# One-hot tables of an edge sort: four columns per compare in place of one

### Which function is being tuned?

```python
att = (q[dst] * key_e).sum(-1) * rel_pri[etype] / sqrt_dk
seg = dst * r + etype
m = jax.ops.segment_max(att, seg, num_segments=s)
ex = jnp.exp(att - m[seg])
den = jax.ops.segment_sum(ex, seg, num_segments=s)
alpha = ex / den[seg]
hmsg = jax.ops.segment_sum(alpha[..., None] * val_e, seg, num_segments=s)
```

### Which lines change?

Each compare of one column (a tensor-scalar instruction, whose scalar is a per-partition float32 value) gives way to a compare of four columns (a tensor-tensor instruction, both operands read by broadcast). The ring of tables in `sort_count` grows from 8 to 16 columns, and the waits of TensorE count sets of four in place of columns. In `sort_view` a third column of the table (the source) is turned too, into a new tile.

```diff
 class EdgeList:
+        self.source = sb("source", [P, self.windows], I32) if kinds > 1 else self.index
...
 def sort_count(nc, st, stage, lst, tl):
-        RING = 8
+        RING, SET = 16, 4
...
-                for c in range(C):
+                for c in range(0, C, SET):
                     if c >= RING:
-                        dve.wait_ge(counted, c - RING + 1)
-                    nc.vector.tensor_scalar(low_hot[:, c % RING, :], tl.iota[:, 0:P], tl.payload[:, c, 1:2], None, ALU.is_equal).then_inc(low_ready, 1)
-                    nc.vector.tensor_scalar(high_hot[:, c % RING, :], tl.iota[:, 0:lst.high], tl.high_col[:, c:c + 1], None, ALU.is_equal).then_inc(high_ready, 1)
+                        dve.wait_ge(counted, c - RING + SET)
+                    at = c % RING
+                    nc.vector.tensor_tensor(low_hot[:, at:at + SET, :], tl.iota[:, 0:P].unsqueeze(1).to_broadcast([P, SET, P]),
+                                            tl.payload[:, c:c + SET, 1:2].to_broadcast([P, SET, P]), ALU.is_equal).then_inc(low_ready, 1)
+                    nc.vector.tensor_tensor(high_hot[:, at:at + SET, :], tl.iota[:, 0:lst.high].unsqueeze(1).to_broadcast([P, SET, lst.high]),
+                                            tl.high_col[:, c:c + SET].unsqueeze(2).to_broadcast([P, SET, lst.high]), ALU.is_equal).then_inc(high_ready, 1)
...
-                    pe.wait_ge(low_ready, c + 1)
-                    pe.wait_ge(high_ready, c + 1)
+                    pe.wait_ge(low_ready, c // SET + 1)
+                    pe.wait_ge(high_ready, c // SET + 1)
...
 def sort_place(nc, st, stage, lst, tl):
-                        pe.wait_ge(low_ready, c + 1)
-                        pe.wait_ge(high_ready, c + 1)
+                        pe.wait_ge(low_ready, g + 1)
+                        pe.wait_ge(high_ready, g + 1)
...
                 def spread(g):
-                    for k in range(GROUP):
-                        c = g * GROUP + k
-                        if c >= HOTS:
-                            dve.wait_ge(found, c - HOTS + 1)
-                            dve.wait_ge(chosen, c - HOTS + 1)
-                        nc.vector.tensor_scalar(low_hot[:, c % HOTS, :], tl.iota[:, 0:P], tl.payload[:, c, 1:2], None, ALU.is_equal).then_inc(low_ready, 1)
-                        nc.vector.tensor_scalar(high_hot[:, c % HOTS, :], tl.iota[:, 0:H], tl.high_col[:, c:c + 1], None, ALU.is_equal).then_inc(high_ready, 1)
+                    c = g * GROUP
+                    if c >= HOTS:
+                        dve.wait_ge(found, c - HOTS + GROUP)
+                        dve.wait_ge(chosen, c - HOTS + GROUP)
+                    at = c % HOTS
+                    nc.vector.tensor_tensor(low_hot[:, at:at + GROUP, :], tl.iota[:, 0:P].unsqueeze(1).to_broadcast([P, GROUP, P]),
+                                            tl.payload[:, c:c + GROUP, 1:2].to_broadcast([P, GROUP, P]), ALU.is_equal).then_inc(low_ready, 1)
+                    nc.vector.tensor_tensor(high_hot[:, at:at + GROUP, :], tl.iota[:, 0:H].unsqueeze(1).to_broadcast([P, GROUP, H]),
+                                            tl.high_col[:, c:c + GROUP].unsqueeze(2).to_broadcast([P, GROUP, H]), ALU.is_equal).then_inc(high_ready, 1)
...
 def sort_view(nc, st, stage, lst):
-        turned = ps("turned", [P, 2, RUN])
+        turned = ps("turned", [P, 3, RUN])
+        views = [(1, lst.low), (3, lst.index)] + ([(0, lst.source)] if lst.kinds > 1 else [])
...
-                for n, f in enumerate((1, 3)):
+                for n, (f, to) in enumerate(views):
...
-                for n, to in enumerate((lst.low, lst.index)):
+                for n, (f, to) in enumerate(views):
...
-                dve.wait_ge(copied, 2)
+                dve.wait_ge(copied, len(views))
```

More of the change, by code:

```diff
@@ L1268, in _ @@
                         dve.wait_ge(found, c + 1)
-                        dve.wait_ge(high_ready, c + 1)
+                        dve.wait_ge(high_ready, g + 1)
                         if c >= 2:
```

### Where does the old version spend its time?

The page is one execution under the profiler, slowest core; times in us unless marked ns, Lnnn a source line. Parts: engine busy times, 40 slices in busy tenths (PEclk is TensorE's granted clock), DMA queues, the critical chain, the costliest instruction groups (busy, mean ns, idle before and its releaser), DMA issues. The chain is left out here.

```text
span 13227.1 us, 120299 instructions
## 1 busy us (share of the span) xinstructions
PE 8254.8 (62%) x30001; PEld 5192.9 (39%) x30001; DVE 7996.2 (60%) x18687; ACT 3662.7 (28%) x7804; POOL 4104.1 (31%) x3463
## 2 busy tenths in 40 slices
PE   0355545682959696888636699247715775607758
PEld 0233334352849575764315566112211232301127
DVE  0566666693321421254566631899989988899952
ACT  0011100031002001201000013059907983309951
POOL 0688888365025103401737600000000003300025
PEclk9999999996959786899766689679958987859978
DMA  9222222111517662504423300111111114211126
GB/s 383 29 0 0 0 0 0 5 38 26 172 53 235 169 170 96 180 10 189 128 71 95 85 10 10 47 49 51 42 54 49 50 38 127 73 53 51 52 90 201
DMA packets 770351, 1051.98 MB, mean 80 GB/s; under 512 B 249147, under 2 KB 565045, under 8 KB 759018
## 3 DMA queue, kind: packets, MB, share of 16 engines
q1 hardware_dynamic: 482514, 697.13, 16.6%
q0 software_dynamic: 287440, 350.13, 12.1%
HBM read 772.97 MB, written 273.99 MB: 79 GB/s over the span
## 5 line engine op out<-in xcount | busy, mean ns | idle before, releaser
L771 POOL DMA_INDIRECT edge_counts<-build_merged,build_cell x672 | 1048.2, 1560 | 217.3 <-issue 156.7
L1839 POOL COPY l_2s_total<-l_2s_e 128x512 f32<-128x512 f32 (+1 forms) x7 | 4.3, 620 | 3339.6 <-DVE l_2s_e L1910 3339.6
L358 POOL IOTA f_gate_ranks<- 128x8 int32 (+2 forms) x4 | 0.6, 138 | 2632.7 <-SPq L346 1264.9
L799 PE MATMUL build_sums<-build_addend,build_same 128*128 128x2 f32 x1344 | 394.3, 363 | 506.0 <-DVE build_same L874 506.0
L1820 PE MATMUL l_0s_acc<-l_0s_e,nodes_b 128*65 128x512 f32 (+1 forms) x1400 | 621.4, 579 | 136.9 <-DVE l_0s_e L1910 118.1
L1820 PE MATMUL l_1s_acc<-l_1s_e,nodes_b 128*65 128x512 f32 (+1 forms) x1400 | 622.0, 579 | 135.9 <-DVE l_1s_e L1910 116.9
L771 POOL DMA_INDIRECT edge_weights<-build_merged,build_cell x416 | 651.7, 1567 | 133.9 <-issue 129.3
L2991 PEld LDWEIGHTS f_experts_pre<-_experts_rows_transposed,f_experts_w_first 128*128 128x128 f32 x2880 | 685.8, 328 | 12.6 <-issue 6.6
L1820 PE MATMUL f3as_acc<-f3as_e,nodes_b 128*5 128x512 f32 (+1 forms) x1400 | 597.1, 558 | 146.4 <-DVE f3as_e L1910 127.4
L2991 PE MATMUL f_experts_pre<-_experts_rows_transposed,f_experts_w_first 128*128 128x128 f32 x2880 | 683.3, 392 | 6.4 <-DMA f_experts_b_first<-in_L_ffn_b,f_experts_index_first 6.4
L792 PE MATMUL build_keyrow<-identity,build_keycol 128*128 128x128 f32 x672 | 317.8, 473 | 582.0 <-DVE build_keycol L860 579.5
(11 more groups left out here) (650 smaller groups left out, 21107.4 us busy)
## 6 DMA issues: line engine op xcount, KB each, us to landing
edge_counts<-clear_fill SPq DMA_DIRECT2D x20, 4002.5 KB, 88.7
edge_weights<-clear_fill SPq DMA_DIRECT2D x10, 4002.5 KB, 91.5
l_sum_block_in<-edge_counts SPq DMA_DIRECT2D x25, 1600.0 KB, 8.3
edge_mask<-l_sum_block_out SPq DMA_DIRECT2D x50, 800.0 KB, 6.6
l_sum_masked_in<-edge_counts SPq DMA_DIRECT2D x25, 1600.0 KB
l_sum_block_in<-edge_weights SPq DMA_DIRECT2D x25, 1600.0 KB, 15.1
l_0s_count_in<-edge_counts SPq DMA_DIRECT2D x150, 256.0 KB, 2.6
l_1s_count_in<-edge_counts SPq DMA_DIRECT2D x150, 256.0 KB, 2.6
```

The lines of the kernel that those rows point to most:

```text
L771: pool.indirect_dma_start(out=table, out_offset=bass.IndirectOffsetOnAxis(ap=cell[g][:, k, n:n + 1], axis=0), in_=merged[g][:, k, n:n + 1] ...
L799: nc.tensor.matmul(sums[g][:, 0:2], same[g][:, k, :], addend[:, k, :], start=True, stop=True).then_inc(sum_ready[g], 1)
```

### How fast was the old version?

| what | value |
|---|---|
| median of 3 runs | 13251.08 us (13244.81 to 13257.82) |
| profiled execution | 13228.65 us, its span 13227.1 us |
| mean granted TensorE clock | 0.847 |
| VectorE busy in the span | 7996.2 us (60%) |
| GpSimd busy in the span | 4104.1 us (31%) |
| TensorE matmuls busy in the span | 8254.8 us (62%) |
| count, first compare to last matmul | 2518.5 to 2662.0 us |
| placing, first matmul to the end of the last scatter seen | 2669.2 to 3232.5 us |
| read back of the sorted table issued | 3259.1 us |

### What happened to the run time?

Run time stayed within half a per cent, up by 0.29%.

The kernel takes 13290.2 us (median of ten runs, 13278.57 to 13297.07), against 13251.08 us before (ten runs, 13238.92 to 13257.82). The ratio is 1.0029 with an interval from 1.0019 to 1.0039: 39 us slower. The profiled execution took a span of 13276.7 us at a granted clock of 0.847, as before.

The account below looks back on a forecast made before the run. The prediction took VectorE to bound the count and GpSimd's scatters the placing, one after the other; 11 (count) + 38 (scatters) + 1 (third view) = 50 us, so 13301 us, 0.4% slower, range 13262 to 13335 us.

Parts of the forecast that it names:

- the count gets longer, by 11 us: In the count, two wide compares take 1.47 to 1.5 us per four columns against 1.38: 10 to 12 us more.
- VectorE's time in the placing is hidden: In the placing, GpSimd's scatters go on after VectorE has stopped, so VectorE's own saving or loss doesn't set the end.
- compares with two SBUF inputs hold up the scatters, by 38 us: In the placing, scatters starting inside a wide compare wait for its rest less 0.15 us: 31 to about 70 us, 38 taken.
- the case that the two neighbours hold as one: In the placing, both wide compares of a group hold scatters as one: up to 0.7 us per group, about 70 us.
- today's short compares leave the scatters alone: In the placing before the change, the short compares leave each scatter at 0.96 us busy.
- the third transposed view adds about 1 us: In `sort_view`, turning a third column of the table adds about 1 us.
- The way to the other side: Scatters not held, wide compares under 1 us per four columns: count some 40 us shorter, about 13211 us; chance of faster 0.05.

### Why was the prediction right in its direction and near in size?

The prediction added up 50 us (11 for the count, 38 for the scatters, 1 for the third view); 39 were measured, with an interval from 25 to 52. The direction and both causes were right. The size came near partly by luck: the term of the count was 3 us too small, and that of the scatters 13 us too large.

The main cause of the 39 us is the form of the compare. A tensor-tensor of this kind is slower per column on VectorE than the tensor-scalars it replaces, which makes the count 13.9 us longer. And with both inputs in SBUF a wide one holds up GpSimd's scatters, which set the end of the placing: 25.2 us.

**That the count gets longer, by 11 us: right, and 3 us too small.** The count is VectorE alone. The prediction took 1.47 to 1.5 us for two wide compares against 1.38 for eight short ones; they take 1.503 against 1.375, over 104 sets 13.3 us, and the last products end 0.5 us later. With the wide compares in the count alone, the kernel took 15.6 us more (interval from 1.3 us faster to 24 slower, by its ratio of 0.9999 to 1.0018), and each set took 1.504 us. The same tensor-tensor form at one column per compare, in a single run, separates the terms of that cost. A column then costs 0.479 us for 128 + 200 elements; with four columns per pair of compares it costs 1.504/4 = 0.376 us. The difference of 0.103 us is three quarters of two fixed costs, so one is 0.069 us, and what is left is (0.479 - 0.137)/328 = 1.04 ns per element. The tensor-scalar pair took 0.344 us for the same 328 elements, 128 of them in 0.16 us and 200 in 0.18, so that 72 elements more cost it only 0.02 us. Wide compares save three fixed costs in four, but of a form that pays 0.34 us for its elements alone. That is already what the old pair took in all. The Trainium skill, in "VectorE: DVE Perf Modes", section "Side-by-side: where the cycles go for N=2048 bf16", has the basic mode at one element per cycle of 0.96 GHz, which is 1.04 ns; the runs here agree.

**That VectorE's time in the placing is hidden: right.** VectorE stops at about 3117 us, the scatters go on to 3288 at one each 1.27 us.

**That compares with two SBUF inputs hold up the scatters, by 38 us: the mechanism right, the size too large.** This is the term that was mis-sized. The working, in which a scatter waits for the rest of the compare less 0.15 us, gave 31 us, and the trace shows 29.0 us of holding inside the wide compares (26.8 in those of the high digit, 2.2 in those of the low). The 7 us on top were a share of the case that the two neighbours hold as one. They did not: the three scatters that started early in a low-digit compare lost 0.50 us each, the rest of that compare, and nothing to the high-digit one behind it. (With one-column tensor-tensors 3 scatters of 176 did wait through their neighbours, for 1.3 us each.) The term also left out what the change takes away: the short compares had held 1.2 us, and the holding elsewhere fell from 20.0 to 17.2 us, so that some 25 us remain net. With the wide compares in the placing alone, the kernel took 23.2 us more (interval from 11 to 37), and the scatters were busy for 445.9 us against 423.0 before.

That for these compares it is the second SBUF input, and not the length or the grouping, was shown by reading the iota, the row of numbers that the digits are compared with, from PSUM in the same wide compares: the scatters' busy time went from 448.2 to 419.1 us and the loss of the kernel from 39.1 to 12.8 us, though the compares lasted as long (980 and 688 ns against 986 and 690). The Trainium skill, in "SBUF — State Buffer", section "Who interferes with whom", states that a VectorE instruction with two SBUF inputs contends with a GpSimd instruction that reads SBUF, and one with at most one such input, outside the 2-port modes, does not. These runs agree for the wide compares (29.0 us of holding with two SBUF inputs, 0.1 us with one), with GpSimd's part played by an indirect DMA whose offsets and payload lie in SBUF; which of its accesses is held is not shown.

**That today's short compares leave the scatters alone: right in effect.** The 117 scatters that started inside them were held for 1.2 us in all. The reason is their length: a tensor-scalar holds a scatter too, 0.04 us with 0.17 left of a short one, 0.71 us with 0.85 left of one over 2048 elements.

**That the third transposed view adds about 1 us: right.** The time from the read back of the sorted table to the next stage's first load grew by 1.2 us.

**The way to the other side, a count shortened by wide compares at under 1 us for four columns: did not happen.** Four columns took 1.504 us, at 1.04 ns per element. Whether the float32 digit or the broadcasts keep them there was not tried.

The trace after shows a span 49.6 us longer, 42.1 of them in the stretch of the change; the rest lies outside it, within the 18 us by which runs of this kernel differ.

### What carries over to other kernels?

Before short instructions are merged into a wide one, see what one costs from start to next start, not by its busy time, and whether the merge changes the form: here 832 tensor-scalars of 0.25 us busy each took only 0.17 us apiece, and 208 tensor-tensors in their place took longer in all. And where GpSimd's DMAs set the pace of a stage, VectorE's free time is not free: a long instruction with both inputs in SBUF delays a scatter that starts inside it by nearly the rest of it. For the wide compares an operand moved to PSUM took that away. Look at the long instructions that were there before, too: the tensor-scalars over 2048 elements cost this stage 18.4 us of holding, more than the change to the count.

### What did the runs show of the hardware that was not expected?

A tensor-scalar with a single tensor input, from SBUF to SBUF, holds scatters as the wide tensor-tensor does. In the kernel before 25 scatters lost 18.4 us to the 26 instructions of this kind over 2048 elements (1.20 us each from start to next start, 0.59 ns per element); with the compares' iota in PSUM the same instructions still cost 16.8 us. So one tensor input alone does not make an instruction harmless.

The holding is not spread evenly. In the changed kernel 39 of the held scatters lost about 0.5 us, each with 0.62 to 0.68 us left of the compare. Most held scatters come in a fixed pattern: 2861.40, 2868.29, 2877.07, 2884.00, 2892.76, 2899.79 us, 6.9 to 7.0 and 8.8 us apart in turn, two groups of four columns each time. Those that start inside the low-digit compare do so mostly near its end, with 0.17 us left on average, and cost almost nothing. An even spread would have given 23 and 8 us for the two digits (0.75²/2/1.27 and 0.45²/2/1.27 us per group, times 104); the trace has 26.8 and 2.2. That the holding itself brings the two engines into step is a guess.

The last 0.13 us or so of a compare's record do not hold a scatter: 0.53 us are lost where 0.66 are left, 0.85 where 0.97 are.
